# A graph convolution on one core: target one-hots built by one compare per batch, source one-hots for sixteen tiles, deeper rings for the degree count

**Profile.** One profiled execution on the slowest core, in us unless ns is written; L12 is line 12 of the kernel. 1 busy time (PEld: TensorE's weight loads), 2 busy tenths in 40 slices (PEclk: granted clock), 3 DMA queues, 4 the chain that ended last, 5 costly groups with the idle time before them and its releaser, 6 DMA issues.

```text
span 2955.9 us, 93772 instructions
## 1 busy us (share of the span) xinstructions
PE 2166.1 (73%) x36894; PEld 1793.7 (61%) x36895; DVE 2672.2 (90%) x8846; ACT 1913.9 (65%) x5195; POOL 736.2 (25%) x704
## 2 busy tenths in 40 slices
PE   2455555555561777777788888895999999999980
PEld 2445544444321666666677666674888888888870
DVE  9999999999987888888999999995999999999970
ACT  5878778878663764545466656664777776777760
POOL 2000000000000222222623333310313234545546
PEclk9556566665685888999899999997999999999995
DMA  4000000000023333333345555556667775555631
GB/s 105 1 1 1 1 1 1 1 1 1 22 64 42 109 96 92 93 99 93 78 100 115 123 122 121 119 129 183 163 208 208 212 205 157 139 140 141 141 101 20
DMA packets 226744, 276.99 MB, mean 94 GB/s; under 512 B 109050, under 2 KB 121834, under 8 KB 226044
## 3 DMA queue, kind: packets, MB, share of 16 engines
q1 hardware_dynamic: 203996, 243.55, 28.7%
q0 software_dynamic: 22304, 27.40, 6.9%
HBM read 219.15 MB, written 51.81 MB: 92 GB/s over the span
## 4 chain that ended last, share of the span: by engine, by line
DVE 45%; PE 44%; issue 5%; ACT 2%; POOL 2%; DMA 1%; SPq 1%; another core or an unknown queue 1%; DVEq 0%; POOLq 0%
PE ps L1318 23%; PE ps L1266 14%; DVE oh L1882 11%; DVE keys L1558 7%; DVE keys L1559 6%; DVE oh L1410 6%; PE ps L1202 3%; DVE keys L1808 2%; DVE keys L1576 1%; DVE keys L1577 1%; DVE arena L1410 1%; PE ps L1292 1%; DVE keys L1601 1%; DVE k_e L1650 1%; POOL out L868 1%
## 5 line engine op out<-in xcount | busy, mean ns | idle before, releaser
L1084 ACT ACTIVATE grow_t<-ps 128x384 bf16<-128x384 f32 x2744 | 1148.0, 497 | 706.7 <-PE ps L1266 636.0
L1882 DVE TENSOR_SCALAR oh<-io_h,dl 128x256 bf16<-128x256 int16 x5476 | 1167.2, 294 | 32.2 <-remote 15.2
L1318 PE MATMUL ps<-grow_t,oh 128*128 128x192 bf16 x10952 | 1083.8, 251 | 7.6 <-issue 5.5
L1318 PEld LDWEIGHTS ps<-grow_t,oh 128*128 128x128 bf16 x10952 | 900.3, 100 | 140.2 <-issue 118.0
L1266 PE MATMUL ps<-arena,keys 128*32 128x192 bf16 x21952 | 622.1, 252 | 191.6 <-DVE keys L1808 99.2
L1266 PEld LDWEIGHTS ps<-arena,keys 128*32 128x32 bf16 x21952 | 448.0, 98 | 325.9 <-issue 288.6
L995 ACT ACTIVATE grow_t<-colf,arena 128x128 bf16<-128x128 f32 x1888 | 555.2, 391 | 33.5 <-PE ps L1130 33.5
L907 POOL DMA_INDIRECT zring<-table,sidx x296 | 298.9, 1010 | 706.5 <-PE ps L1266 668.8
L1130 PE MATMUL ps<-oh,grow_t 128*128 128x147 bf16 x1888 | 244.0, 302 | 237.6 <-ACT grow_t L995 172.5
L1130 PEld LDWEIGHTS ps<-oh,grow_t 128*128 128x128 bf16 x1888 | 194.0, 129 | 283.4 <-issue 152.1
L1808 DVE TENSOR_SCALAR keys<-keys,rowf 128x1024 bf16<-128x1024 int16 x686 | 336.3, 490 | 25.1 <-DMA keys<-srel 7.6
(11 more groups left out here) (232 smaller groups left out, 1452.0 us busy)
## 6 DMA issues: line engine op xcount, KB each, us to landing
keys<-srel SPq DMA_DIRECT2D x686, 256.0 KB
out<-res SPq DMA_DIRECT2D x50, 512.0 KB
table<-arena SPq DMA_DIRECT2D x19, 384.0 KB, 2.8
table<-sgn_l SPq DMA_DIRECT2D x73, 96.0 KB
zring<-table,sidx POOLq DMA_INDIRECT x296
nodes<-arena SPq DMA_DIRECT2D x73, 64.0 KB
arena<-in_L_rec_edge_index SPq DMA_DIRECT2D x2, 1171.5 KB, 6.0
arena<-nodes,oidx POOLq DMA_INDIRECT x108
```

Source lines behind the costliest of these rows:

```text
L1084: act.activation(grow[:, (layer * NB + j) % DEEP, h * 2 * ROW:(h + 1) * 2 * ROW], psum[HALF_BANK[layer][HB * j + h][0]][:, 0:2 * ROW], ACT ...
L1318: mm = pe.matmul(sums(sl, k), dwin[:, (layer * NB + j) % DEEP, t, k * P:(k + 1) * P], grow[:, (layer * NB + j) % DEEP, t * ROW:(t + 1) * ROW],
L1882: made = dve.tensor_scalar(dwin[:, (layer * NB + j) % DEEP, c % BT, :], io_h[:, :], dl[:, c:c + 1], None, ALU.is_equal)
```

**Old kernel.**

- time, median of 3 runs: 2952.67 us (2952.14 to 2952.69)
- profiled execution, its own time: 2957.68 us
- span of the profile: 2955.9 us
- TensorE matmul (PE), busy: 2166.1 us, 73%
- TensorE weight load (PEld), busy: 1793.7 us, 61%
- VectorE (DVE), busy: 2672.2 us, 90%
- ScalarE (ACT), busy: 1913.9 us, 65%
- GpSimd (POOL), busy: 736.2 us, 25%
- granted TensorE clock, mean: 0.844
- PE busy from 2250 to 2900 us (layer 2): 615.6 of 650 us, DVE 601.2 us
- weight loads of the scatter (line 1318), busy: 900.3 us in 10952
- weight loads of the gather (line 1266), busy: 448.0 us in 21952

**Task.**

```python
def gcn_conv(x, W, b, src, dst, n):        # n = 18750 nodes, 300000 random edges
    h = x @ W
    deg = jnp.zeros((n,), h.dtype).at[dst].add(1.0) + 1.0
    dinv = jax.lax.rsqrt(deg)
    norm = dinv[src] * dinv[dst]
    agg = jax.ops.segment_sum(h[src] * norm[:, None], dst, num_segments=n)
    return agg + h * (dinv * dinv)[:, None] + b

src, dst = edge_index[0], edge_index[1]
h = gcn_conv(emb, W1, b1, src, dst, 18750)      # 64 -> 128
nodes = gcn_conv(h, W2, b2, src, dst, 18750)    # 128 -> 64
return nodes[input.reshape(-1)].reshape(512, 200, 64)
```

**Patch.**

- The eight compares of a batch with one scalar per partition (`dwin`) become one `tensor_tensor` compare of 2048 elements: a broadcast iota, each value doubled (`iorep`, now 256 wide), against the targets, now kept as bf16 (`dl_h`). The result lies interleaved by two tiles, so that the scatter's weights are read with a step of two elements.
- The source one-hots are built for 16 tiles in one instruction (`PT`), 3 buffers of 16 tiles in place of 4 of 8; their rows arrive by DMA in 2 buffers of 16 tiles.
- The degree count has 8 buffers instead of 5 for the block one-hots and 8 instead of 4 for the step rows; VectorE builds the lanes of every sixth half instead of every fifth, ScalarE the rest. The halves are spread otherwise over the sort steps, and ScalarE may run ahead of a turn. The signs are made at step 16 instead of before the first.

```diff
@@ -50,10 +50,10 @@
 HALVES = EC // HH
-LANES_BY_DVE = [n for n in range(HALVES) if n % 5 == 4]
-LANES_BY_ACT = [n for n in range(HALVES) if n % 5 != 4]
-BLOCK_BUFS, LANE_BUFS, STEP_BUFS = 5, 2, 4
-AT_ONCE, PER_STEP, PER_TURN = 8, (2,), 1
+LANES_BY_DVE = [n for n in range(HALVES) if n % 6 == 5]
+LANES_BY_ACT = [n for n in range(HALVES) if n % 6 != 5]
+BLOCK_BUFS, LANE_BUFS, STEP_BUFS = 8, 2, 8
+AT_ONCE, PER_STEP, PER_TURN, AHEAD_OF_TURN = 8, (2, 2, 2, 2, 2, 3), 0, 3
@@ -78,7 +78,10 @@
 DEEP = 3
-SBUFS = 4
+SBUFS = 3
+RBUFS = 2
+PT = 2 * BT
+NP = -(-NB // 2)
 AHEAD = 4
@@ -172,8 +175,8 @@
         keys_h = keys[:, :].bitcast(BF16)
-        s_oh = keys_h[:, 0:SBUFS * BT * P].rearrange("p (s e) -> p s e", s=SBUFS)
-        srow = keys_h[:, SBUFS * BT * P:2 * SBUFS * BT * P].bitcast(I16).rearrange("p (s e) -> p s e", s=SBUFS)
+        s_oh = keys_h[:, 0:SBUFS * PT * P].rearrange("p (s e) -> p s e", s=SBUFS)
+        srow = keys_h[:, SBUFS * PT * P:(SBUFS + RBUFS) * PT * P].bitcast(I16).rearrange("p (s e) -> p s e", s=RBUFS)
         k_e = sb("k_e", [P, COLS], F32)
@@ -183,24 +186,32 @@
         it_y = sb("it_y", [P, 1], I32)
-        iorep = sb("iorep", [P, BLOCKS, TT], BF16)
-        oh = sb("oh", [P, max(BLOCK_BUFS * BLOCKS * HH, DEEP * BT * SUP * P)], BF16)
-        grow_t = sb("grow_t", [P, max(STEP_BUFS * P * HH, DEEP * BT * ROW)], BF16)
-        steps_oh = grow_t[:, 0:STEP_BUFS * P * HH].rearrange("p (s e) -> p s e", s=STEP_BUFS)
-        block_oh = oh[:, 0:BLOCK_BUFS * BLOCKS * HH].rearrange("p (s e) -> p s e", s=BLOCK_BUFS)
+        iorep = sb("iorep", [P, SUP * P, TT], BF16)
+        oh = sb("oh", [P, max(5 * BLOCKS * HH, DEEP * BT * SUP * P)], BF16)
+        grow_t = sb("grow_t", [P, max(4 * P * HH, DEEP * BT * ROW)], BF16)
+        steps_oh = [grow_t[:, n * P * HH:(n + 1) * P * HH] for n in range(4)]
+        block_oh = [oh[:, n * BLOCKS * HH:(n + 1) * BLOCKS * HH] for n in range(5)]
         LANES_AT = 4 * EC + LANE_BUFS * P * HH // 2
         lane_oh = raw[:, 4 * EC:LANES_AT].bitcast(BF16).rearrange("p (s e) -> p s e", s=LANE_BUFS)
         key_t = raw[:, LANES_AT:LANES_AT + ECOLS]
+        MORE_AT = LANES_AT + EC
+        more_blocks = raw[:, MORE_AT:MORE_AT + 3 * BLOCKS * HH // 2].bitcast(BF16)
+        block_oh += [more_blocks[:, n * BLOCKS * HH:(n + 1) * BLOCKS * HH] for n in range(3)]
         grow = grow_t[:, 0:DEEP * BT * ROW].rearrange("p (s e) -> p s e", s=DEEP)
-        dwin = oh[:, 0:DEEP * BT * SUP * P].rearrange("p (s t e) -> p s t e", s=DEEP, t=BT)
+        dwin = oh[:, 0:DEEP * BT * SUP * P].rearrange("p (s h e t) -> p s h e t", s=DEEP, h=HB, t=TT)
         zring = sb("zring", [P, RING, ROW], BF16)
         ooh = sb("ooh", [P, OHRING, SUP * P], BF16)
+        for spare in (zring, ooh):
+            flat_spare = spare[:, :, :].rearrange("p n e -> p (n e)")
+            steps_oh += [flat_spare[:, n * P * HH:(n + 1) * P * HH] for n in range(2)]
         res = sb("res", [P, 2, BB * F], F32)
         zt = res
         io_h = sb("io_h", [P, SUP * P], I16)
-        dl = sb("dl", [P, DO + OT], F32)
+        dl = sb("dl", [P, max(DO // 2 + OT, 2 * RCOLS)], F32)
+        dl_h = dl[:, 0:DO // 2].bitcast(BF16)
+        dl_o = dl[:, DO // 2:DO // 2 + OT]
         sidx = sb("sidx", [P, OT], I32)
...
@@ -743,13 +754,12 @@
             def sources_in(layer, p):
-                sp.wait_ge(s_ready, layer * NB + max(p - SBUFS + 1, 0) + FREE)
+                sp.wait_ge(s_ready, layer * NP + max(p - RBUFS + 1, 0) + FREE)
                 if layer == 0:
-                    sp.wait_ge(rel_out, 16 * (p * BT // P + 1))
-                n = min(BT, GT * P - p * BT)
-                sp.dma_start(srow[:, p % SBUFS, 0:n * P],
-                             srel[p * BT:p * BT + n, :].rearrange("t e -> (t e)").rearrange("(a x) -> a x", a=1)
-                             .to_broadcast([P, n * P])).then_inc(srow_in[p % SBUFS], 16)
+                    sp.wait_ge(rel_out, 16 * (p * PT // P + 1))
+                sp.dma_start(srow[:, p % RBUFS, :],
+                             srel[p * PT:(p + 1) * PT, :].rearrange("t e -> (t e)").rearrange("(a x) -> a x", a=1)
+                             .to_broadcast([P, PT * P])).then_inc(srow_in[p % RBUFS], 16)
             rel_store(0)
...
@@ -789,10 +799,10 @@
             pool.iota(it_y[:, 0:1], pattern=[[1, 1]], base=0, channel_multiplier=1).then_inc(iotas, 1)
-            pool.iota(iorep[:, :, :], pattern=[[1, BLOCKS], [0, TT]], base=0, channel_multiplier=0,
+            pool.iota(iorep[:, :, :], pattern=[[1, SUP * P], [0, TT]], base=0, channel_multiplier=0,
                       allow_small_or_imprecise_dtypes=True).then_inc(iotas, 1)
             pool.iota(cell[:, :], pattern=[[P, GT]], base=0, channel_multiplier=1).then_inc(iotas, 1)
-            pool.wait_ge(hist_oh, 1)
+            pool.wait_ge(hist_oh, AT_ONCE // 2 + 1)
             pool.iota(sgn_t[:, 6, :], pattern=[[0, P]], base=0, channel_multiplier=0,
...
@@ -1030,7 +1040,7 @@
             def lanes_before(n):
-                return HALVES if n >= LAST_TURN else BUILT[n] - 1
+                return HALVES if n >= LAST_TURN else min(BUILT[n] + AHEAD_OF_TURN, HALVES)
             n_turn = 0
@@ -1115,7 +1125,7 @@
             def count_half(n):
-                blk = block_oh[:, n % BLOCK_BUFS, :].rearrange("p (s j t) -> p s j t", s=HH // TT, t=TT)
+                blk = block_oh[n % BLOCK_BUFS].rearrange("p (s j t) -> p s j t", s=HH // TT, t=TT)
                 pe.wait_ge(hist_oh, n + 1)
...
@@ -1264,7 +1274,7 @@
                         mm = pe.matmul(bank[q * ROOM:(q + 1) * ROOM, t % 2 * ROW:(t % 2 + 1) * ROW],
-                                       s_oh[:, j % SBUFS, t * P + q * ROOM:t * P + (q + 1) * ROOM],
+                                       s_oh[:, j // 2 % SBUFS, (j % 2 * BT + t) * P + q * ROOM:(j % 2 * BT + t) * P + (q + 1) * ROOM],
                                        xtab[:, (w * WIN + q) * ROW:(w * WIN + q + 1) * ROW], start=True, stop=True)
@@ -1315,18 +1325,18 @@
                     for k in range(SUP):
-                        mm = pe.matmul(sums(sl, k), dwin[:, (layer * NB + j) % DEEP, t, k * P:(k + 1) * P],
+                        mm = pe.matmul(sums(sl, k), dwin[:, (layer * NB + j) % DEEP, t // TT, k * P:(k + 1) * P, t % TT],
                                        grow[:, (layer * NB + j) % DEEP, t * ROW:(t + 1) * ROW],
                                        start=False, stop=(w == CELLS - 1 and k == SUP - 1))
                     if t == BT - 1 or c == ST - 1:
                         mm.then_inc(ymm, 1)
-                pe.wait_ge(s_ready, layer * NB + FREE + 1)
+                pe.wait_ge(s_ready, layer * NP + FREE + 1)
                 def gather_half(x):
                     bank_free(*HALF_BANK[layer][x][1])
-                    if x and x % HB == 0:
-                        pe.wait_ge(s_ready, layer * NB + FREE + x // HB + 1)
+                    if x and x % (2 * HB) == 0:
+                        pe.wait_ge(s_ready, layer * NP + FREE + x // (2 * HB) + 1)
                     for t in (x % HB * 2, x % HB * 2 + 1):
...
@@ -1490,13 +1500,15 @@
             link(dve.tensor_copy(k_b[:, ECOLS:ALL], k_b[:, ECOLS - 1:ECOLS].to_broadcast([P, ALL - ECOLS])))
-            dve.wait_ge(iotas, 4 + SB - 6)
-            link(dve.tensor_scalar(sgn_t[:, 6, :], sgn_t[:, 6, :], odd[:, 0:1], None, ALU.add))
-            for sgn in (sgn_t[:, 6:7, :], sgn_l):
-                link(dve.tensor_scalar(sgn[:, :, :], sgn[:, :, :], 1.0, -2.0, ALU.is_equal, ALU.mult))
-                link(dve.tensor_scalar(sgn[:, :, :], sgn[:, :, :], 1.0, None, ALU.add))
             for n in range(AT_ONCE // 2, AT_ONCE):
                 one_hots(n)
+
+            def signs():
+                dve.wait_ge(iotas, 4 + SB - 6)
+                link(dve.tensor_scalar(sgn_t[:, 6, :], sgn_t[:, 6, :], odd[:, 0:1], None, ALU.add))
+                for sgn in (sgn_t[:, 6:7, :], sgn_l):
+                    link(dve.tensor_scalar(sgn[:, :, :], sgn[:, :, :], 1.0, -2.0, ALU.is_equal, ALU.mult))
+                    link(dve.tensor_scalar(sgn[:, :, :], sgn[:, :, :], 1.0, None, ALU.add))
             def deg_step(i):
@@ -1563,6 +1575,8 @@
                 deg_step(i - DEG_AT)
+                if i == 16:
+                    signs()
                 if before:
@@ -1681,7 +1695,7 @@
                 link(dve.tensor_scalar(src_of, pt[:, 0:P].bitcast(I32), 255, None, ALU.bitwise_and))
-                link(dve.tensor_copy(dl[:, g * P:(g + 1) * P], src_of))
+                link(dve.tensor_copy(dl_h[:, g * P:(g + 1) * P], src_of))
                 dve.sem_inc(targets_ready, 1)
...
@@ -1802,10 +1816,10 @@
                 def s_build(p):
-                    dve.wait_ge(srow_in[p % SBUFS], 16 * (layer * len(range(p % SBUFS, NB, SBUFS)) + p // SBUFS + 1))
+                    dve.wait_ge(srow_in[p % RBUFS], 16 * (layer * len(range(p % RBUFS, NP, RBUFS)) + p // RBUFS + 1))
                     if p >= SBUFS:
```

(39 more changed lines are left out.)

**Forecast.** The prediction took VectorE to bound layer 1 and TensorE layer 2. Savings of 85, 62 and 8 us in layer 1, 10 in layer 2 and 25 in the count sum to 190 us: 2763, predicted as 2765 us, range 2715 to 2830.

**Outcome.** Run time went down by 7.3%.

The changed kernel takes 2735.79 us (median of 4 runs, 2734.50 to 2738.89) against 2952.68 us: a ratio of 0.9267, 95% interval 0.9251 to 0.9283, or 217 us less. The span of its profile is 2733.2 us against 2955.9 us: each profile is one execution, and that of the kernel before was 5 us above its median, so the spans differ by 223 us.

| stretch, us | before | after | difference |
|---|---|---|---|
| start to the first scatter (sort, count) | 969.5 | 926.6 | -42.9 |
| layer 1, first 160 batches (nearly all list preparation) | 538.8 | 416.1 | -122.7 |
| layer 1, the other 183 batches | 524.5 | 474.7 | -49.8 |
| between the layers | 35.3 | 34.8 | -0.5 |
| layer 2, 343 batches | 802.1 | 795.0 | -7.1 |

What follows compares the result with a forecast made beforehand.

Steps and rivals of the forecast that it cites:

- The main cause: Layer 1: VectorE bounds the loop, 593 of 600 us busy from 1400 to 2000 us; the change takes 0.58 us a batch off it.
- The price: Target compare of 2048 elements: estimated at 1230 ns against 1750 ns for eight compares, 520 ns less a batch.
- The source build: Source compares: 890 ns for 16 tiles against 1012 ns, 60 ns less a batch.
- VectorE's other time before 1400 us: Layer 1, 960 to 1400 us: VectorE busy 370 of 440 us, the rest mostly waits inside its own chain.
- gains add, up to TensorE's time: Layer 1: TensorE's work unchanged; of VectorE's 116 us, 85 taken as TensorE leaves 93; of 73 us, 62 taken.
- The terms of layer 1: Layer 1: 62 us less before 1400 us, 85 from 1400 to 2000 us, 8 from the last 20 batches.
- Layer 2: Layer 2: TensorE sets the pace, 616 of 650 us busy, so only 10 us less.
- The sort and the count: Count: 25 us of ring-buffer waits mostly go, nine fewer lane compares give 6; with moved signs 25 us taken.
- The sum: Whole kernel: all terms together 190 us less, so 2763 us.
- The layout's risk: Scatter's weights: stepped load costing 164 instead of 82 ns, kernel near 3300 us; strongest way to slower, slower given 0.05.

**Why the prediction was right, and which of its steps were not.**

The forecast was 2765 us (2715 to 2830); measured were 2735.79 us. Its terms, one by one:

**The main cause, as forecast: VectorE spends less time on the one-hots, and it sets the pace of layer 1.** Of the 223 us between the two traces, 173 lie in layer 1, where VectorE was busy 988 us before and 796 after. With the one target compare cut into eight pieces of 256 elements, and everything else of the change kept, the kernel took 2902.3 us: 167 us of the gain were lost, by the traces 126 in layer 1 and 34 in layer 2. The price was taken well: 1230 ns estimated for the compare of 2048 elements, 1219 measured. The Trainium skill, in "VectorE: DVE Perf Modes", section "The perf-mode tier table (the rule you actually need)", gives 1224 ns for a `tensor_tensor` on 2048 bf16 elements; the trace agrees.

**Why one instruction is cheaper is not its rate.** The two-tensor compare takes 682 ns for 1024 elements and 1219 for 2048: 0.52 ns an element and about 145 ns fixed. The scalar compare of int16, at medians of 476 ns for 1024 and 747 ns for 2048, takes 0.26 ns an element and about 205 ns fixed. So the new compare is half as fast an element and wins only since seven of eight fixed costs go; in eight pieces it was busy 1156 us in all, against 1167 us for the scalar compares. The Trainium skill, in "VectorE: DVE Perf Modes", section "The TRN2 errata — SBUF-src ops pay a fixed extra latency per instruction", says that many small tiles pay such a cost each; these runs agree.

**The source build was mis-sized.** The prediction took 890 ns for sixteen tiles and so 60 ns less a batch; it was 751 ns and 130 ns less. The slope had been drawn from busy time, where short instructions overlap at their ends, to the longer form; a slope between medians, (476 - 277) ns over 768 elements = 0.26 ns, would have given about 740 ns. Made alone it took 42 us off the kernel, about what 343 x 0.13 us in layer 1 gives. The prediction gave the source build 0.06 of the 0.58 us a batch, a tenth; alone it gives 42 us beside the target compare's 99.

**That VectorE's other time before 1400 us was waits inside its own chain was misread.** The prediction said so of the 70 us in which VectorE was not busy there, and its rows showed no waits. In the first 160 batches of the kernel before, VectorE is idle for 69 us:

```profile
DVE oh L1882 <- remote: 15.2, 16, 1.4
DVE oh L1882 <- PE ps L1318: 9.4, 18, 0.8
DVE arena L1739 <- DMA arena<-over: 7.9, 1, 7.9
DVE arena L1812 <- PE ps L1318: 5.5, 7, 1.4
...
PE ps L1266 <- DVE keys L1808: 56.3, 32, 10.1
```

All its waits for its own instructions make 16 us. 17 us are for TensorE, and 19 for a release that the profile calls "remote", before the target compare and the sums (lines 1882 and 1812), which in the code wait for TensorE's scatter. So the two engines held each other up in turn, and VectorE did not set the pace alone.

**That gains add, up to TensorE's time, was wrong both ways.** The prediction took VectorE's saving at nearly its full size until TensorE's busy time of the kernel before is reached, and held that busy time fixed. With the target compare alone VectorE was busy 84 us less in the first 160 batches, and only 62 of them came out; with the source build alone it was busy 14 us less, and 30 came out; with the whole change it was busy 101 us less, and 123 came out, 31 more than 62 and 30. In the later 183 batches the two parts alone gave 45 and 16 us and the whole change 50, so over both loops the extra is 20 us (180 against 160). These are differences of single traces: the same 160 batches took 539 us in the kernel before and 535 with only the start changed.

What moved beside the waits is TensorE's busy time. For the same 7737 matmuls it was 426 us before, 419 with the source build alone, 406 with the target compare alone and 384 with the change, and the granted clock in the stretch was 0.90, 0.92, 0.94 and 0.99. Its two levels are 1.2 and 2.4 GHz. By the clock records of the traces it stands at 1.2 GHz for 110 of the 539 us before, falling to it 26 times, for 83 us (19 falls) with the source build alone, for 53 us (14 falls) with the target compare alone and for 8 us (one fall) with the change. The longest of these stretches, from 1363 us of the kernel before on, begins while TensorE stands still for 10.1 us, its longest wait for the source build; before the first twenty its single waits had been at most 0.5 to 2.2 us. The Trainium skill describes this in "TensorE: Matmul & The Clock Gate", section "HAM oscillation — how this bites in real kernels": idle gaps throttle the array, and what comes next runs slow. The longest stretch agrees with it, and in the first twenty the clock also fell among shorter waits.

An estimate from these times: work at 1.2 GHz takes twice as long, so half the time at 1.2 GHz is lost, 55, 41, 26 and 4 us, and these differ from the changed kernel's 4 us by 51, 37 and 22 us, where TensorE's busy time differs by 42, 35 and 23 us. So the clock accounts for most of TensorE's lower busy time. Of the extra 31 us only 15 are TensorE's busy time (42 against 20 + 7); the other 16 are waits that went. No run held the clock alone.

A theory that the extra came from the source build's lead fell: with it one batch further ahead TensorE's 60 us of waits for it went, and the time stayed (ratio 0.9656 against 0.9671). Left open is why a kernel whose source build covers sixteen tiles in two instructions is 27 us faster in those batches (447.3 us) than one that builds eight tiles further ahead (474.0 us) at nearly the same VectorE busy time. The first of them also has the changed degree count and start, and no run had both new compares without these, so that they play a part in the extra is not excluded.

**The terms of layer 1.** For the first 125 batches 62 us were forecast, and they lost 91; the next 200 lost 81 where 85 were forecast; the last 18 lost 1 where 8 were forecast. Together the layer was forecast at 155 us and gave 173. The term that was mis-sized is the first: VectorE's preparation work sits in those batches, and so did the waits of the two engines for each other and most of the lowered clock. The 200 batches hold a new cost that the prediction did not have: VectorE waits 19.6 us for lists that GpSimd fetches by indirect DMA, and TensorE 19.2 us behind it. In the kernel before VectorE came late enough not to wait for them at all. So this term came out near its forecast in part by luck: without that wait it would have lost some 20 us more, by estimate.

**Layer 2: right.** TensorE sets its pace (busy 793 of 795 us), 10 us were forecast and 7 measured, though VectorE was relieved of 159 us there. But VectorE's busy time is not all that counts there: with the target compare in eight pieces it was busy 767 us, less than the 775 us of the kernel before, and the layer took 829 us instead of 802. Why is open.

**The sort and the count: 25 us forecast, 43 measured.** The 25 us of VectorE's waits for ring buffers went, as forecast, and by the prediction's estimate nine fewer lane compares give 6; no run took these alone. What was missed is a collision at the start: two conversions by VectorE of 3.72 and 11.01 us took 1.38 us each once GpSimd's sign iotas came later. With only that moved the first scatter came 12 us earlier and the kernel took 2941.3 us against 2951.7. Both durations stood in the trace of the kernel before: 11.01 us beside 1.38 us for conversions of the same size.

**The sum.** The parts by the traces are 43 us of sort and count, 173 of layer 1 and 7 of layer 2, 223 us against the 190 forecast. The two large misses, of the first batches and of the start, go the same way, so the range held because it was wide enough for them.

**The layout's risk did not come true.** The scatter's weights with a step of two elements load in 98 ns, like the contiguous ones, also in these loops at the full clock. The way to a slower kernel that the prediction named, a doubled load time and 3300 us, did not come about.

**What to carry to other kernels.**

Fit a fixed cost and a slope for each kind of instruction from two sizes in the trace, using durations and not busy time; a slower rate an element can still win by far if it takes eight fixed costs down to one. When an engine that feeds TensorE is relieved, look at the granted clock of the stretch: TensorE's busy time in it is itself a product of the waits, and two partial reliefs can give more than their sum, here 123 us against 92 in one stretch. A wait that is listed as large can vanish without a gain, as the 60 us for the source build did; what counts is the engine whose work stands behind it. And look for new single long waits in the changed trace: an engine made faster can arrive before data that it never had to wait for, as VectorE did here for 19.6 us.

**What the runs showed of the hardware that was not expected.**

GpSimd's iotas stretch VectorE's `tensor_scalar` conversions of 2345 elements from 1.38 to as much as 11.01 us, while the one-hot compares with two tensor inputs that meet the same iotas in the changed kernel keep their 0.76 us each. The Trainium skill, in "SBUF — State Buffer", section "Who interferes with whom", has VectorE's two-port modes and GpSimd lock each other out and spares two-input instructions against GpSimd work that only writes; these rows agree.

GpSimd's indirect DMA issues grew longer as VectorE's compares changed: the kernel with the target compare alone, then that with the source build alone, the compare in eight, and the changed kernel.

```profile
L909 POOL DMA_INDIRECT zring<-table,sidx x296 | 369.6, 1249 | 564.5 <-PE ps L1268 515.5
```
```profile
L909 POOL DMA_INDIRECT zring<-table,sidx x296 | 307.6, 1039 | 671.7 <-PE ps L1268 631.8
```
```profile
L917 POOL DMA_INDIRECT zring<-table,sidx x296 | 516.2, 1744 | 475.8 <-PE ps L1276 444.5
```
```profile
L917 POOL DMA_INDIRECT zring<-table,sidx x296 | 405.4, 1370 | 522.5 <-PE ps L1276 473.3
```

The kernel before had 1010 ns. So they are longer with the two-tensor compare, cut in eight more than whole, and the wider scalar build hardly lengthens them by itself. GpSimd's spans are rough. Over the whole kernel GpSimd was not the limit, busy 931 of 2733 us, but for about 20 us of layer 1 it was: there VectorE and TensorE stood still until the last of its list fetches had landed. The issues of these fetches were longer as well (64 of them, mean 1361 ns before and 1474 ns in the changed kernel).
